# A new order of warm-up, first tiles and hub work, and one pair of h tiles added on GpSimd for the column sums

## The edit

TensorE: eight small f32 products on the constant `onehot` come ahead of the wait for the identity; 10 and 5 warm-up products stand before and after the raw weights' transposes instead of 6 and 13, and the bias transpose moves behind those of the raw weights. The copy of the raw transposed weights goes from ScalarE to VectorE. VectorE's first tiles, the bias copy, bias1(1) and set_aside(2, 1) change places; so do weights_back, h_tile(0, 1), colsum_back and set_hubs_f32 on ScalarE, and the additions of bias 2 on GpSimd. The two h tiles of sample 0 are added on GpSimd (`h_pair`), and colsum(0) sums that one tile. On the sync engine the wait for the stores moves behind the flag's branch.

```diff
--- before.py
+++ after.py
@@ -77,6 +77,7 @@
         w_raw = sb("w_raw", [P, KT, S])
         w_t32 = sb("w_t32", [P, KT, S])
         w_t = sb("w_t", [P, 2, KT, S], F16)
+        h_pair = sb("h_pair", [P, N])
         ident = sb("ident", [P, P])
         onehot = sb("onehot", [P, 2 * 32])
         ramp = sb("ramp", [P, QUAD])
@@ -177,6 +178,7 @@
         s_norm = sem("norm_ready")
         s_warm = sem("table_loaded")
         s_h = sem_per_tile("h_ready")
+        s_pair = sem("h_tiles_added")
         s_hhi = sem_per_tile("h_hi_ready")
         s_hlo = sem_per_tile("h_lo_ready")
         s_cs = sem("colsum_done")
@@ -254,7 +256,7 @@
 
 
 
-        PE_ORDER = (("bias",), ("warm", 6), ("weights_raw",), ("warm", 13),
+        PE_ORDER = (("warm_early", 8), ("warm", 10), ("weights_raw",), ("bias",), ("warm", 5),
                     ("gemm1_k0", 0, 0, 0), ("gemm1_k0", 0, 1, 1), ("weights",), ("bound_row",),
                     ("gemm1_k1", 0, 0, 0), ("gemm1_k1", 0, 1, 1), ("bound_all",), ("colsum", 0),
                     ("gemm1_k0", 1, 0, 2), ("gemm1_k1", 1, 0, 2), ("colsum", 1),
@@ -306,6 +308,7 @@
 
         HUBS_OF_ACT = 4
         PRODUCT1_RAW = (0,)
+        PAIRED = (0,)
 
         def product1_scale(n, m):
             return sc1_raw[:, 0:1] if n in PRODUCT1_RAW else sc1[:, m, 0:1]
@@ -351,9 +354,9 @@
                         sp.dma_start(out[n, m * P:(m + 1) * P, cols], result[:, n, m, cols]).then_inc(s_stored, 16)
             flag = read_flag(sp, "any_sp")
 
-            sp.wait_ge(s_stored, 16 * stores)
-
             def any_sp(n):
+
+                sp.wait_ge(s_stored, 16 * stores)
                 for k in range(KT):
                     sp.dma_start(any_x[:, k], x[n, k * P:(k + 1) * P, :]).then_inc(a_x, 16)
 
@@ -462,6 +467,12 @@
                     ins = pool.tensor_copy(g_split[:, n, :, :, bass.ds(v, 1)], u_split[:, n])
                 ins.then_inc(s_hubset[n], 1)
 
+            def add_pair(n):
+
+                for k in range(KT):
+                    pool.wait_ge(s_h[n][k], 1)
+                pool.tensor_tensor(h_pair[:, :], h_f32[:, n, 0], h_f32[:, n, 1], ALU.add).then_inc(s_pair, 1)
+
             def add_bias2(n, m):
                 pool.wait_ge(s_bias_t, 1)
 
@@ -470,10 +481,13 @@
                                    ).then_inc(s_xb[n][m], 1)
 
             bound()
+            add_bias2(0, 0)
+            add_pair(0)
+            add_bias2(0, 1)
             w_split()
-            add_bias2(0, 0)
-            add_bias2(0, 1)
             scales()
+            for k in range(KT):
+                add_bias2(1, k)
             for n in range(1, B):
                 for k in range(KT):
                     if n in PRODUCT1_F32:
@@ -485,8 +499,6 @@
             gather(pool, pool.tensor_copy, hubs[1], 1)
             hubs[0] = hub_registers(pool, 0)
             hubs += [hub_registers(pool, n) for n in (2, 3)]
-            add_bias2(1, 0)
-            add_bias2(1, 1)
             gather(pool, pool.tensor_copy, hubs[2], 2)
             set_hubs_f32(0, hubs[0])
             gather(pool, pool.tensor_copy, hubs[3], 3)
@@ -512,12 +524,6 @@
                     nc.scalar.activation(w_scaled[:, m], adj_sb[:, m], ACT.Copy, scale=setup[:, WSC, m:m + 1]
                                          ).then_inc(s_wscaled, 1)
 
-            def weights_raw_back():
-
-                act.wait_ge(w_raw_transposed, 1)
-                nc.scalar.activation(w_raw[:, :, :].rearrange("p k s -> p (k s)"), ps_ring[2][:, 1], ACT.Copy
-                                     ).then_inc(w_raw_ready, 1)
-
             def weights_back():
 
                 act.wait_ge(w_transposed, 1)
@@ -603,14 +609,13 @@
                                      bias=q8[:, n, m:m + 1]).then_inc(s_ghi[n][m], 1)
 
             std_dev(0, 0)
-            weights_raw_back()
             h_tile(0, 0)
             std_dev(0, 1)
             weights_scaled()
+            h_tile(0, 1)
             std_dev(1, 0)
-            h_tile(0, 1)
+            weights_back()
             std_dev(1, 1)
-            weights_back()
             h_tile(1, 0)
             std_dev(2, 0)
             h_tile(1, 1)
@@ -623,8 +628,8 @@
             h_tile(3, 0)
             h_tile(3, 1)
             h_high(3, 0)
+            colsum_back()
             h_high(3, 1)
-            colsum_back()
             set_aside(1, 0)
             set_aside(1, 1)
             q_values()
@@ -634,8 +639,8 @@
             g_tile(0, 0)
             g_tile(0, 1)
             g_tile(1, 0)
+            set_hubs_f32(0, hubs0)
             g_tile(1, 1)
-            set_hubs_f32(0, hubs0)
             g_high(1, 1)
             set_aside(3, 1)
             g_tile(2, 0)
@@ -722,6 +727,11 @@
                 V.tensor_reduce(st(BABS).rearrange("p (m o) -> p m o", o=1),
                                 ps_bias[:, 0:KT].rearrange("p (m o) -> p m o", o=1), AX.X, ALU.max,
                                 apply_absolute_value=True).then_inc(s_b1abs, 1)
+
+            def weights_raw_back():
+
+                dve.wait_ge(w_raw_transposed, 1)
+                V.tensor_copy(w_raw[:, :, :].rearrange("p k s -> p (k s)"), ps_ring[2][:, 1]).then_inc(w_raw_ready, 1)
 
             def row_max():
 
@@ -929,11 +939,11 @@
                                            ).then_inc(s_o[n][m], 1)
 
             identity()
-            bias_copy()
             for hf in range(NH):
                 bn_part(0, 0, hf)
             bn_end(0, 0)
             norm(0, 0)
+            weights_raw_back()
             row_max()
             bn_part(0, 1, 0)
             row_floor()
@@ -941,10 +951,14 @@
             row_power()
             bn_end(0, 1)
             row_inverse()
-            for tile, then in zip(TILES[1:], TILES[2:]):
+            bias_copy()
+            bn_part(1, 0, 0)
+            row_scale()
+            norm(0, 1)
+            bn_part(1, 0, 1)
+            bn_end(1, 0)
+            for tile, then in zip(TILES[2:], TILES[3:]):
                 bn_part(*then, 0)
-                if then == TILES[2]:
-                    row_scale()
                 inverse_std(*tile)
                 newton_a(*tile)
                 bn_part(*then, 1)
@@ -964,13 +978,13 @@
             rank()
             doubts()
             bias1(0)
-            bias1(1)
             excess(0)
             hub_excess_of_mean(0)
             add_q(0, 0)
-            set_aside(2, 1)
+            bias1(1)
             add_q(0, 1)
             hub_value(0)
+            set_aside(2, 1)
             set_aside(3, 0)
             bias1(2)
             g_high(1, 0)
@@ -1099,7 +1113,6 @@
         def _(pe):
             MM = nc.tensor.matmul
             pe.wait_ge(consts, 3)
-            pe.wait_ge(s_ident, NQ + 1)
 
             def weights_raw():
 
@@ -1124,12 +1137,18 @@
 
             def colsum(n):
 
-                for k in range(KT):
-                    pe.wait_ge(s_h[n][k], 1)
+                if n in PAIRED:
+                    pe.wait_ge(s_pair, 1)
+                    summands = [h_pair]
+                else:
+                    summands = [h_f32[:, n, k] for k in range(KT)]
+                for k, src in enumerate(summands):
+                    if n not in PAIRED:
+                        pe.wait_ge(s_h[n][k], 1)
                     for q in range(NQ):
 
                         ins = MM(ps_cs[QUAD * q:QUAD * (q + 1), 0:QW], onehot[:, QUAD - n:2 * QUAD - n],
-                                 h_f32[:, n, k, q * QW:(q + 1) * QW],
+                                 src[:, q * QW:(q + 1) * QW],
                                  start=(n == 0 and k == 0), stop=(n == B - 1 and k == KT - 1))
                 ins.then_inc(s_cs, 1)
 
@@ -1225,14 +1244,20 @@
                 last = QUAD * (NQ - 1) + B
                 MM(ps_flag, rows_used[0:last, :], flags[0:last, :], start=True, stop=True).then_inc(s_flagall, 1)
 
+            def warm_early(count):
+
+                for _ in range(count):
+                    MM(ps_ring[2][0:64, 0, 0:64], onehot[:, :], onehot[:, :], start=True, stop=True)
+
             def warm(count):
 
+                pe.wait_ge(s_ident, NQ + 1)
                 for _ in range(count):
                     MM(ps_ring[2][:, 0, 0:P], ident[:, :], ident[:, :], start=True, stop=True)
 
             for step in PE_ORDER:
                 {"colsum": colsum, "gemm1_k0": gemm1_k0, "gemm1_k1": gemm1_k1, "gemm2": gemm2, "sums": sums,
-                 "warm": warm, "weights": weights, "weights_raw": weights_raw, "bias": bias,
+                 "warm": warm, "warm_early": warm_early, "weights": weights, "weights_raw": weights_raw, "bias": bias,
                  "bound_row": bound_row_of_all, "bound_all": bound_to_all, "flag": flag}[step[0]](*step[1:3])
 
             def any_pe(n):
```

## What the kernel has to compute

```python
h = jnp.maximum(_layernorm(x, axis=-1), 0.0)
# _construct_adj: from the column means of h a graph on the 1024 columns is made.
fv = h.mean(axis=1)                       # column sums choose the columns
nf = fv / jnp.linalg.norm(fv, axis=1, keepdims=True)
sim = nf[:, :, None] * nf[:, None, :]
_, idx = jax.lax.top_k(sim, kk + 1)       # kk = 8
idx = idx[..., 1:]
# _gc, twice, with the same 256x256 W = adj:
h = x @ W.T + b
return jnp.einsum('bij,bjh->bih', adj / deg, h)
# result
x = x + _L0_gnn_ref(h, adj, L0_gnn_b1, adj, L0_gnn_b2)
```

## Baseline

| what | value |
|---|---|
| median of 3 runs | 73.19 us |
| profiled execution, its own time | 72.93 us |
| its span, slowest core | 71.1 us (cores 69.5 to 71.1) |
| mean granted clock, cores | 0.980 to 1.000 |
| PE busy | 61.1 us (86%) |
| DVE busy | 54.2 us (76%) |
| ACT busy | 47.6 us (67%) |
| POOL busy | 33.5 us (47%) |
| chain that ended last | PE 82% |
| PE idle ahead of gemm2 (L1193, f32) | 0.8 us, ended by POOL g_f L451 |

### Profiler output for the unedited kernel

One profiled execution on the slowest core, in us unless ns is written; L12 is line 12 of the kernel. 1 busy time (PEld: TensorE's weight loads), 2 busy tenths in 40 slices (PEclk: granted clock), 3 DMA queues, 4 the chain that ended last, 5 costly groups with the idle time before them and its releaser, 6 DMA issues.

```text
span 71.1 us, 1183 instructions; the slowest of 8 cores (69.5 to 71.1 us)
## 1 busy us (share of the span) xinstructions
PE 61.1 (86%) x298; PEld 32.2 (45%) x298; DVE 54.2 (76%) x163; ACT 47.6 (67%) x92; POOL 33.5 (47%) x98
## 2 busy tenths in 40 slices
PE   0079999999999999999999977999999999999000
PEld 0079998454354333464444423444443444447000
DVE  4756999916999988459297999999999999476300
ACT  1701477719497869999889999999999995000000
POOL 5000004006967999999705981989738450000000
PEclk9999999999999999999999999999999999999965
DMA  0898999993000000000000000000606806786440
GB/s 10 297 252 237 270 302 313 378 309 136 9 0 9 0 0 0 0 0 0 0 9 0 0 0 9 0 0 0 286 9 249 341 5 279 311 342 248 173 145 0
DMA packets 3025, 8.76 MB, mean 123 GB/s; under 512 B 324, under 2 KB 840, under 8 KB 3016
## 3 DMA queue, kind: packets, MB, share of 16 engines
q1 hardware_dynamic: 2864, 8.52, 35.2%
q10 hardware_dynamic: 152, 0.13, 0.5%
HBM read 4.46 MB, written 4.19 MB: 122 GB/s over the span
## 4 chain that ended last, share of the span: by engine, by line
PE 82%; DMA 4%; DVE 2%; POOL 2%; issue 1%; ACTq 1%; POOLq 0%
PE ps_ring L1193 32%; PE ps_ring L1166 31%; PE ps_ring L1231 10%; PE ps_cs L1131 5%; DMA bias_rows<-b 4%; DVE g_f L862 2%; PE ps_ring L1110 1%; POOL hub_p L325 1%; PE ps_mv L1217 1%; ACTq L501 1%; POOL g_f L451 1%; DVE h_f L927 1%; PE ps_ring L1121 1%; PE ps_mv L1205 0%; PE ps_mv L1210 0%
## 5 line engine op out<-in xcount | busy, mean ns | idle before, releaser
L1193 PE MATMUL ps_ring<-g_split,w_t 128*128 128x512 f16 (+1 forms) x78 | 15.9, 363 | 0.0
L927 DVE SCALAR_TENSOR_TENSOR h_f<-ps_ring,sc,x_sb 128x512 f32<-128x512 f32 (+1 forms) x17 | 11.6, 714 | 2.1 <-PE ps_ring L1193 2.0
L1193 PEld LDWEIGHTS ps_ring<-g_split,w_t 128*128 128x128 f16 x78 | 7.6, 98 | 8.3 <-issue 0.6
L768 DVE BATCH_NORM_STATS2 stats<-x_sb 128x6 f32<-128x512 f32 x16 | 10.8, 682 | 0.0
L1166 PE MATMUL ps_ring<-h_split,w_t 128*128 128x512 f16 x48 | 10.5, 379 | 0.0
L543 ACT ACTIVATE h_f<-x_sb,nmr,rstd 128x1024 f32<-128x1024 f32 x8 | 9.9, 1237 | 0.3
L429 POOL TENSOR_TENSOR h_split<-h_f,h_split 128x1024 f16<-128x1024 f32 x4 | 8.5, 2134 | 0.2
L1193 PE MATMUL ps_ring<-g_f,w_t 128*128 128x512 f32 x16 | 7.1, 597 | 0.8 <-POOL g_f L451 0.8
L916 DVE SCALAR_TENSOR_TENSOR g_split<-g_f,q,g_split 128x1024 f16<-128x1024 f32 x6 | 7.5, 1280 | 0.2
L1166 PE MATMUL ps_ring<-h_f,w_t 128*128 128x512 f32 x16 | 7.7, 612 | 0.0
L576 ACT ACTIVATE g_f<-g_f,bq,sc 128x1024 f32<-128x1024 f32 x6 | 7.4, 1230 | 0.0
(11 more groups left out here) (114 smaller groups left out, 85.7 us busy)
## 6 DMA issues: line engine op xcount, KB each, us to landing
x_sb<-x SPq DMA_DIRECT2D x8, 512.0 KB, 9.7
out<-h_f SPq DMA_DIRECT2D x6, 512.0 KB, 2.8
out<-h_f SPq DMA_DIRECT2D x3, 256.0 KB, 2.7
adj_sb<-adj SPq DMA_DIRECT2D x1, 256.0 KB, 4.3
out<-h_f SPq DMA_DIRECT2D x1, 128.0 KB, 2.7
out<-h_f ACTq DMA_DIRECT2D x1, 128.0 KB, 3.1
bias_rows<-b ACTq DMA_DIRECT2D x2, 1.0 KB
```

The source lines that it names most:

```text
L768: c.mark(V.bn_stats(stats[:, n, k, hf], x_sb[:, n, k, hf * HALF:(hf + 1) * HALF]))
L927: V.scalar_tensor_tensor(result[:, n, m, cols], place(n, m, cols), sc2[:, m:m + 1], x_sb[:, n, m, cols], ALU.mult, ALU.add).then_inc(s_o[n ...
L1193: ins = MM(place(n, m, cols), w[:, m * P:(m + 1) * P], src[:, cols], start=z == 0, stop=z == len(terms) - 1)
```

## A guess before measuring

TensorE, busy almost without a break once GpSimd's hub columns let gemm2 start, was taken to bound the kernel. Later hubs 0.6, ScalarE's idle 0.35 and the front 0 summed to about 0.95 us later: 74.1 us, range 72.6 to 75.2.

## Timing with the edit

Run time went up by 1.1%.

The changed kernel takes 74.07 us (median of 7 runs, 73.67 to 74.45) against 73.19 us before: a ratio of 1.0109, with a 95% interval of 1.0068 to 1.015, so about 0.8 us slower (0.0109 x 73.19). The profiled execution took 73.77 us, and its slowest core spans 71.7 us (core 5, the same core whose rows of before are shown).

A forecast was written before the change was run, and what follows sets the result against it.

The forecast's parts named there:

- The gate of the end: TensorE idles 0.83 us before 43.08 until GpSimd sets the first sample's hub columns; the end moves with that start.
- The set-aside moved behind hub_value: VectorE, after product 1's second relu tile: add_q, hub_value, then the copy GpSimd's gather awaits; gemm2 0.6 us later.
- last summand: GpSimd: gather and first sample's hub columns take 1.95 us, up to TensorE's start, then forecast at 43.7.
- The copy of the column sums ahead of the second h_high: ScalarE: the copy ends near 29.33, the maxima at 29.67; an idle 0.35 us in an otherwise full engine.
- The front nets zero: VectorE's front: about 1.2 and 0.75 us come in, 1.60 and about 0.35 go out; net zero.
- the copy of the raw weights with a wait for its transposes: VectorE's front: this copy and its wait come in, adding about 1.2 us.
- the norm that is no longer interleaved: VectorE's front: the un-interleaved norm comes in, adding 0.75 us.
- the 1.60 us wait for the bound's row: VectorE's front: this wait goes out, saving 1.60 us.
- 0.35 at the start: VectorE's front: about 0.35 us at its start goes out, a saving.
- The rival of the prediction: Transposes done by first norm's end, tiles early: VectorE gains 1.60 us and more, kernel ends at 72.6 us; faster 0.25.
- TensorE's saved work: Ten fewer warm-up passes before the first product, eight fewer column-sum passes, some 3.5 us; only widens the gap.
- The sum: Whole kernel: 0.6 + 0.35 + 0, about 0.95 us later; slower given a chance of 0.67.

The follow-up runs named there:

- the new front alone: The changed kernel with the whole order of the hub work put back as in the kernel before; 73.23 us, ratio 0.9996 to the kernel before.

## Afterwards

### Why the prediction was right, and where its steps were off

**Main cause.** The new order of the hub work delays the first product of gemm2, behind which TensorE is busy to the end. With that order alone put into the kernel before, the time went from 73.23 to 73.90 us; with all of the change except that order it was 73.23 us, the same as before. The stretch from the last h tile to gemm2 grew from 14.84 to 15.55 us on the slowest core, and by 0.7 to 0.8 us on each of the others. Two moves in that order are each shown by a run that moves that line alone back ahead (the set-aside) or back behind (the column sums): the set-aside, VectorE's copy of a finished product that GpSimd's gather of sample 2's hub columns waits for (the stretch fell by 0.71 us), and ScalarE's copy of the column sums (by 0.32). In both the time fell by 0.3 us only, with ratios whose intervals overlap that of the whole change. Beneath the first lies GpSimd's list, where the gather stands ahead of the first sample's hub columns: with those two exchanged the stretch fell by 1.43 us.

**The gate of the end: right.** The prediction said that the end moves with TensorE's start on gemm2, which waits for GpSimd's hub columns, and that work saved ahead of it only widens the gap. The idle time there grew from 0.83 to 1.27 us, TensorE's end follows 22.89 us behind in both kernels, and with the hub columns set before the gather on GpSimd the gap vanished and the ratio fell from 1.0109 to 0.9975.

**The set-aside moved behind hub_value: right in kind, 0.6 us forecast, 0.44 measured.** The prediction had VectorE do add_q and hub_value, the step that gives the hub columns their values, ahead of the copy that the gather waits for. From the end of the accumulator read of g(0, 1), the first sample's second tile, to gemm2 it took 43.08 - 39.28 = 3.80 us before and 44.01 - 39.77 = 4.24 us after, 0.44 more. With the copy of the column sums put back and the set-aside left where the change has it, the stretch from the last h tile to gemm2 is still 0.39 us longer than before (15.23 against 14.84). The term was mis-sized for the most part in its last summand: from the gather's start to gemm2 I took 1.95 us from the trace of before, and it took 1.77 us, since the eight copies of the gather took 1.04 us and not 1.32. They ran beside VectorE's copies out of PSUM now, and no longer beside add_q(0, 1); with the set-aside ahead of that add_q the two overlapped again, and the gather took 1.32 us again.

**The copy of the column sums ahead of the second h_high: right, 0.35 us forecast.** The prediction said that ScalarE, with this copy between the two steps that write the upper f16 halves of the last h tiles, would idle until VectorE has the maxima. It idles 0.28 us, and with the copy put back behind both the stretch fell by 0.32 us and the time to 73.75 us.

**The front nets zero: right in the sum, wrong in its items.** The whole new front cost or brought nothing (ratio 0.9996, 0.9963 to 1.0028). The prediction had put 1.2 us on the copy of the raw weights with a wait for its transposes and 0.75 on the norm that is no longer interleaved, and set against them the 1.60 us wait for the bound's row and 0.35 at the start. On core 5 the wait for the bound's row went out as forecast. The copy did not wait there; it starts right behind the norm and takes 0.6 us:

```profile
8.76 0.68 DVE L734 COPY w_raw<-ps_ring 128x512 f32<-128x512 f32 x1
```

On cores 2, 4 and 7, whose first x tile landed earlier than there, it did wait for the transposes, 0.15, 1.04 and 0.53 us. A gap of 0.52 us inside a norm also went out, which the prediction did not have; it is on every core of the kernels with the copy on ScalarE and on none with it on VectorE. From the first statistics to the last h tile's read core 5 took 28.24 - 4.59 = 23.65 us before and 28.46 - 5.66 = 22.80 after, 0.85 less: 1.60 and 0.52 out, 0.60 in, and by subtraction 0.67 in for the rest, which the 0.75 forecast for the norm would explain but no run isolates. The step that failed is the 0.35 us at the start: VectorE, freed from the wait for the bias, waited 2.15 us for the first x tile and began its statistics at 5.66 us instead of 4.59, 1.07 later, so core 5 came out 0.22 us later in all. Where x lands early the front can pay: on core 0 of the kernel after the statistics begin at 4.31 and the last h tile's read at 27.32 us, against 4.59 and 28.24 on core 5 of the kernel before; but on core 4, at 4.14, the wait for the transposes left only 28.07. The latest read of the eight cores is at 28.62 before and 28.49 after. The rival of the prediction, a front that gains 1.6 us and more, had two conditions: on core 5 the transposes were done in time, and the tile did not arrive early.

**TensorE's saved work: wrong in size, right in its use.** The prediction had an earlier first product, from ten warm-up passes fewer, and eight column-sum passes fewer, some 3.5 us of TensorE work. The rows show 38 full-size warm-up passes before and 30 after (7.2 and 5.0 us), but sixteen small ones beside them (2.0 us); column-sum passes are eight fewer, and TensorE's busy time went from 61.1 to 61.3 us. The conclusion, that time won ahead of the hubs only widens waits, held: the first product started at 10.36 us instead of 11.87 (having waited 1.02 us for its h tile); later TensorE waited 0.43 us for h(0, 1), 0.78 us for the bound, 0.31 us for the last column sums and 1.27 us for the hubs.

**The sum.** 0.95 us were forecast for the time, 0.88 us is the difference of the medians and 0.8 us what the ratio says; the hub stretch accounts for 0.71 of it, where 0.95 was forecast. That the forecast of the time came so close is in part luck: the set-aside term was 0.2 us too large, and the zero of the front came from items that were not those of the sum.

**Two moves that the prediction did not price.** The bias additions of sample 1 on GpSimd moved away from add_q(0, 0) on VectorE, which took 1.57 to 1.64 us beside them on seven cores (on core 0 it was add_q(0, 1), with 1.52) and takes 0.75 us now. The row of before, core 5:

```profile
38.16 1.60 DVE L902 TENSOR_SCALAR g_f<-g_f,q 128x1024 f32<-128x1024 f32 x1 [0.17 <-ACT g_f L576]
```

The Trainium skill, page "SBUF — State Buffer", section "Who interferes with whom", says that VectorE and GpSimd contend for one port pair as an exclusive lock and that tensor_scalar, which add_q is, can take part in it when its operands allow a two-port mode; the trace agrees in direction, with 1.60 against 0.75 us. In the kernel before this add_q stood right ahead of the set-aside (39.69, at its end), on the way to gemm2. The other move, bias1(1) ahead of the set-aside, costs 0.57 us of VectorE (39.32 to 39.89). The run with the set-aside put back early shows them against each other: its gather starts 12.87 us after the last h tile, against 12.89 in the kernel before, though bias1(1) and 0.27 us of the column sums' copy now stand ahead of it; the 0.85 us of the faster add_q pay for both. What the bias additions' move is worth in the changed kernel as it stands no run shows.

### What to carry to other kernels

When an engine feeds a gate, look at what stands ahead of it in that engine's list and at what that in turn waits for: a copy moved "out of the way" on VectorE delayed GpSimd's gather, and the gather delayed the columns behind it. In the changed kernel, exchanging the two steps on GpSimd shortened the stretch by 1.43 us, twice what the better place on VectorE gave (0.71); against the old order of the hub work the ratio does not tell them apart (0.9975 and 0.9996, with overlapping intervals). And judge a gain at the front by the slowest core: where the landing of the first load varies by 1.6 to 2.6 us between the cores of one run, a front that no longer waits for anything else passes that variation on.

### What the hardware showed that I had not expected

The first x tile's landing varies between cores of one run: the first statistics begin between 3.99 and 5.70 us in the kernel after (VectorE waiting for x on each core), up to 6.74 us in the run with the set-aside early, and the last h tile's read there comes at 29.54 us, 0.9 us behind the next core.

On VectorE the same 0.5 us gap between two instructions of a norm stands on all 24 cores of the three kernels that copy the raw weights on ScalarE and on none of the 40 of the five that copy them on VectorE, so the move of one instruction went together with a gap of nearly its own size elsewhere in the list.

GpSimd's gather of eight columns took 1.04 to 1.06 us beside VectorE's copies out of PSUM, 1.32 or 1.33 us where it overlapped an add_q of 0.74 us, and 1.49 or 1.50 us on the five cores (one of before, four of the new front alone) where that add_q took 1.52.

The warm-up passes ran at different speeds though the granted clock of their stretches is 1.00 in all of them (2.4 GHz, the upper level): 12 passes in 2.93 us before (244 ns each, from 4.22 us, with only a short transpose ahead of them), and 20 passes in 3.58 us after (179 ns each), which follow sixteen small products that began at 1.51 us. So the granted clock alone does not tell the pace of such passes at the start of a kernel; what else does was not isolated.
